# Second layer of a two-layer attention and ffn kernel: TensorE's order within a step, and both smoothing products on VectorE

## What was changed

TensorE's list in the second layer is put into another order: the ffn product (`add_ffn`) comes first in the step, and the turning of the quantised rows (`turn_quant`) comes before the turning of x1 (`turn_x`). The up half's smoothing product moves from GpSimd to VectorE, right behind the gate half's; GpSimd keeps only the copy of the folded tile. The waits that belong to the moved product fall away or move with it.

```diff
--- before.py
+++ after.py
@@ -1323,7 +1323,7 @@
                                                start=(i == 0 and k == 0), stop=(i == 1 and k == IT - 1))
                 ins.then_inc(down_done, 1)
 
-            in_order([(wide_high, 1), (down, 4), (add_ffn, 0), (wide_low, 1), (turn_x, 0), (turn_quant, 2), (gate_or_up(0), 2),
+            in_order([(add_ffn, 0), (wide_high, 1), (down, 4), (wide_low, 1), (turn_quant, 2), (turn_x, 0), (gate_or_up(0), 2),
                       (turn_hidden, 1), (gate_or_up(1), 2), (lora_out, 1), (turn_inter, 3)])
 
         @block.scalar
@@ -1358,7 +1358,6 @@
                 b = n % 2
                 act.wait_ge(base_done, n + 1)
 
-                wait(act, smoothed, n - 1)
                 wait(act, up_smoothed, n - 1)
                 nc.scalar.activation(x2[:, b, :], wide[:, LOW:NARROW], ACT.Copy).then_inc(x2_made, 1)
 
@@ -1482,6 +1481,10 @@
                 dve.wait_ge(x2_made, n + 1)
                 nc.vector.tensor_tensor(smooth[:, b, 0, :], x2[:, b, :], inv_gu[:, 0, :], ALU.mult).then_inc(smoothed, 1)
 
+            def smooth_for_up(n):
+                b = n % 2
+                nc.vector.tensor_tensor(smooth[:, b, 1, :], x2[:, b, :], inv_gu[:, 1, :], ALU.mult).then_inc(up_smoothed, 1)
+
             def peak_x(n):
                 u, b = n % UNROLL, n % 2
                 dve.wait_ge(smoothed, n + 1)
@@ -1567,7 +1570,7 @@
                     .then_inc(result_made, 1)
 
             in_order([
-                (smooth_for_gate, 2), (make_silu, 3), (peak_x, 2), (scale_x, 2), (times_up, 3), (rate_x, 2), (bias_logits, 1), (await_logits, 1),
+                (smooth_for_gate, 2), (smooth_for_up, 2), (make_silu, 3), (peak_x, 2), (scale_x, 2), (times_up, 3), (rate_x, 2), (bias_logits, 1), (await_logits, 1),
                 (clip_inter, 3), (take_best, 1), (await_best, 1), (make_x1, 0), (find_best, 1), (clip_quant, 2), (cast_best, 1), (smooth_inter, 3),
                 (pick, 1), (peak_inter, 3), (add_picks, 1), (step_inter, 3), (gate_hidden, 1), (rate_inter, 3), (round_inter, 3),
                 (quantise_inter, 3), (split_x, 0), (add_down, 4)])
@@ -1583,14 +1586,7 @@
                 wait(pool, ffn_done, n - 1)
                 nc.gpsimd.tensor_copy(folded[:, b, :].unsqueeze(1), keep["folded"][:, bass.ds(n, 1), :]).then_inc(folded_set, 1)
 
-            def smooth_for_up(n):
-                b = n % 2
-                pool.wait_ge(x2_made, n + 1)
-
-                wait(pool, quant_made, n - 1)
-                nc.gpsimd.tensor_tensor(smooth[:, b, 1, :], x2[:, b, :], inv_gu[:, 1, :], ALU.mult).then_inc(up_smoothed, 1)
-
-            in_order([(set_folded, 0), (smooth_for_up, 1)])
+            in_order([(set_folded, 0)])
 
 
 def build_program(nc, io):
```

## What the kernel has to compute

```python
x = x + _L0_ffn_ref(_L0_cond_ref(x, ...), L0_ffn_kernel)         # "x1" in the kernel
x = x + _L1_ffn_ref(_L1_cond_ref(x, ...), ...)

def _L1_cond_ref(x, language_ids, W, Wr, A, B):
    base = einsum('btd,od->bto', x, W)
    logits = einsum('btd,ed->bte', x, Wr) + bias                  # 8 experts
    topw, topi = top_k(logits, 2)
    gates = sum(one_hot(topi, E) * softmax(topw)[..., None], axis=-2)
    h = einsum('btd,erd->bter', x, A)
    return base + 2.0 * einsum('bter,bte,eor->bto', h, gates, B)

def _dynamic_quant(x, inv_smooth):
    xs = x.astype(float32) * inv_smooth                           # the smoothing product
    scale = maximum(max(abs(xs), axis=-1, keepdims=True) / 127.0, 1e-08)
    return clip(round(xs / scale), -127.0, 127.0), scale

def _L1_ffn_ref(x, ...):
    x_flat = x.astype(bfloat16)
    qg, sg = _dynamic_quant(x_flat, inv_gate)
    qu, su = _dynamic_quant(x_flat, inv_up)
    inter = silu(_quant_gemm(qg, sg, w_gate, s_wgate)) * _quant_gemm(qu, su, w_up, s_wup)
    inter = clip(inter, -10, 10).astype(bfloat16)
    qi, si = _dynamic_quant(inter, inv_inter)
    return _quant_gemm(qi, si, w_down, s_wdown)
```

## Where the time went without the edit

| | us |
|---|---|
| median of 3 runs (2230.32 to 2233.02) | 2231.11 |
| the profiled execution, its own time | 2231.58 |
| its span in the profile | 2229.8 |
| second layer, first to last piece of the chain of waits | 2019.56 to 2227.27 |
| one steady step, from one GpSimd smoothing product (2139.02) to the next (2150.42) | 11.40 |
| in the step whose bf16 rows are made at 2104.14 to 2104.74, TensorE starts to turn the quantised rows at | 2110.82 |

### One profiled run, no edit

How to read it: one execution, slowest core, us unless ns; L and a number is a source line. 1 busy time by engine, 2 the same in 40 slices (tenths; PEclk the granted TensorE clock), 3 DMA queues, 4 the chain that set the end, 5 groups by cost and what they waited for, 6 DMA issues and landing times. The chain is left out here.

```text
span 2229.8 us, 49188 instructions
## 1 busy us (share of the span) xinstructions
PE 2116.4 (95%) x14736; PEld 1846.0 (83%) x14736; DVE 1259.7 (56%) x3940; ACT 1150.0 (52%) x2754; POOL 709.8 (32%) x817
## 2 busy tenths in 40 slices
PE   5999998999994899999999999999999999997997
PEld 4888886888883789889888988988988988896775
DVE  5666665666652655555555555555555555553776
ACT  3433334333332566556656556666665655663443
POOL 0666663666665022211222112221222211211111
PEclk7999999999997899999999999999999999999998
DMA  5233334233335888888888888888888878850110
GB/s 181 81 113 113 113 103 156 81 113 113 113 103 178 287 271 265 252 267 273 256 263 270 256 263 277 257 254 273 266 258 263 274 254 263 275 168 25 48 46 35
DMA packets 310586, 430.34 MB, mean 193 GB/s; under 512 B 30785, under 2 KB 229313, under 8 KB 310530
## 3 DMA queue, kind: packets, MB, share of 16 engines
q1 hardware_dynamic: 273522, 295.41, 42.8%
q0 software_dynamic: 36864, 134.23, 17.8%
q10 hardware_dynamic: 144, 0.01, 0.0%
HBM read 374.87 MB, written 54.67 MB: 193 GB/s over the span
## 5 line engine op out<-in xcount | busy, mean ns | idle before, releaser
L1021 PE MATMUL scores<-k_seq,q_seq 128*128 128x288 f32 (+1 forms) x2048 | 562.8, 397 | 35.8 <-DMA k_seq<-in_k_turned 32.1
L1050 PE MATMUL outs<-probs_t,v_seq 128*128 128x128 f32 x4096 | 543.5, 276 | 0.0
L965 ACT ACTIVATE probs_t<-cached_t 128x512 f32<-128x512 f32 x512 | 305.6, 597 | 410.7 <-PE cached_t L1031 410.6
L1050 PEld LDWEIGHTS outs<-probs_t,v_seq 128*128 128x128 f32 x4096 | 497.4, 192 | 1.3
L1021 PEld LDWEIGHTS scores<-k_seq,q_seq 128*128 128x128 f32 x2048 | 351.9, 192 | 97.6 <-DMA k_seq<-in_k_turned 32.3
L923 DVE RECIPROCAL inverse<-total 128x1 f32<-128x1 f32 x512 | 83.8, 164 | 575.8 <-PE scores L1021 575.2
L957 ACT ACTIVATE probs<-scored,top 128x544 f32<-128x544 f32 x512 | 380.3, 743 | 32.1 <-DVE top L917 31.8
L917 DVE CUSTOM_DVE_ANT_0 scored<-scores,mask_rows 128x544 f32<-128x544 f32 x512 | 361.0, 705 | 23.5 <-PE scores L1021 23.5
L1031 PE MATMUL cached_t<-ident,probs 128*128 128x128 f32 x2048 | 308.6, 273 | 0.0
L889 POOL COPY rows_now<-value_rows 128x4 uint32 (+1 forms) x64 | 12.0, 187 | 925.2 <-PE outs L1050 496.1
L1031 PEld LDWEIGHTS cached_t<-ident,probs 128*128 128x128 f32 x2048 | 255.2, 141 | 52.9 <-issue 2.8
(11 more groups left out here) (178 smaller groups left out, 2369.8 us busy)
## 6 DMA issues: line engine op xcount, KB each, us to landing
k_seq<-in_k_turned SPq DMA_DIRECT2D x1024, 128.0 KB
q_kept<-q_out SPq DMA_DIRECT2D x32, 1024.0 KB, 4.3
q_seq<-q_kept SPq DMA_DIRECT2D x64, 512.0 KB
mask_rows<-mask_rows_kept SPq DMA_DIRECT2D x64, 272.0 KB
w_rows<-in_Wq SPq DMA_DIRECT2D x32, 256.0 KB, 4.3
x_rows<-in_x SPq DMA_DIRECT2D x32, 256.0 KB, 2.9
wo_rows<-in_Wo SPq DMA_DIRECT2D x32, 256.0 KB, 3.1
k_kept<-k_out SPq DMA_DIRECT2D x32, 256.0 KB, 4.7
```

The costliest lines, as they stand in the source:

```text
L965: nc.scalar.activation(probs_t[:, unit % 2, 0:CH, :], cached_t[:, :, :], ACT.Copy).then_inc(cached_kept, 1)
L1021: ins = nc.tensor.matmul(scores[:, low:high].rearrange("p (j t) -> p j t", t=PSIZE), q_seq[:, par, h, :], k_seq[:, par, first:last, h, :], ...
L1050: ins = nc.tensor.matmul(outs[:, i, quad * P:(quad + 1) * P], v_seq[:, par, c, h * D:(h + 1) * D], probs_t[:, unit % 2, c, :], start=(c == ...
```

## A guess before measuring

A loop through all engines, not TensorE, was taken to set the second layer's step; 3.1 us over 15 steps, 0.2 in the last tile and 0.8 at the start gave 4.1 us off 2231.1, so 2227.0 us, range 2224.0 to 2231.0.

## On the chip

The kernel needs nearly the same time, 0.14% less.

The changed kernel takes 2229.18 us (median of 22 runs, 2225.67 to 2232.06), the kernel before 2232.66 us beside it: a ratio of 0.9986, 95% interval 0.9979 to 0.9992. The profiled execution has a span of 2224.9 us.

What follows compares the result with a forecast made beforehand.

Steps and rivals of the forecast that it cites:

- What bounds the layer: Second layer, steps of 11.40 us: a loop through all engines, bf16 rows back to bf16 rows, sets the step, not nearly full TensorE.
- both of TensorE's waits: TensorE's waits per second-layer step: 0.56 us for bf16 rows, 0.48 us for turned quantised rows; filling them leaves the loop as long.
- Peak starts 0.21 us earlier, over 15 steps 3.1 us: VectorE in the second layer: without GpSimd's product in the loop, peak starts 0.21 us earlier per step, 3.1 us over 15.
- 0.2 us more in the last tile: Last tile of the second layer: a further 0.2 us saved beside the 3.1 us over 15 steps.
- TensorE will stand idle for about a microsecond: TensorE in a second-layer step: with its old waits filled, it idles about a microsecond before the turned rows instead.
- 0.8 us at the start: Second layer's start: second tile's ffn product moves into idle time; the expert choice then ends last, so 0.8 us is counted.
- the ffn product's place on the chain: Second layer's start: the second tile's ffn product takes 1.37 us on the chain and moves into an idle time.
- The way to a loss: x1's turning before the gate product takes 0.2 to 0.3 us more than the 0.48 us wait it fills: about 2231 to 2232 us.

## Afterwards

### Why the total was right and its terms were not

The main cause of the measured 3.1 us: with both smoothing products on VectorE the loop that sets a step of the second layer no longer waits for GpSimd's product of 1.68 us, and a steady step falls from 11.40 us to 11.27 us. That change alone, with TensorE in its old order, gives nearly the same step (11.28 us, where TensorE, still turning x1 first, comes last by some 0.1 us) and a ratio of 0.9991 (0.9982 to 1.0000), about 2.0 us. Beside it, the layer's start became 2.4 to 2.8 us shorter in two profiles of the changed kernel, and 1.3 us of that went back in one step at half clock.

- **What bounds the layer** was named rightly: a loop from the bf16 rows through smoothing, peak, rounding, turning and the products back to the bf16 rows. With TensorE's new order alone, GpSimd still smoothing and its copy out of the way, the step stayed at 11.41 us and the time at 1.0002 of before, though both of TensorE's waits were filled. With silu and the product with up moved out of the loop on VectorE and nothing taken from TensorE, the step fell to 10.82 us and the kernel took 2220.48 us.
- **"Peak starts 0.21 us earlier, over 15 steps 3.1 us"** was mis-sized. The second product was priced like the first, 0.69 us. It takes 778 ns in the middle of the layer, because GpSimd's copy of the folded rows, set free by the ffn product at the head of the step, runs beside it. In the last four steps there is no copy left, the product takes 684 ns and the step is the forecast 11.17 us; with the copy removed, or with the ffn product put back behind the down product, the steps in the middle are 11.17 us too. The saving is 0.13 us in each of nine steps, nothing in one of 11.41 us, and 0.23 us in each of the last four. All fifteen steps together saved about 2.1 us, not 3.1 us and 0.2 us more in the last tile, the half-clock step left out.
- **"TensorE will stand idle for about a microsecond"** ahead of the turned rows was right for the steady step (1.02 us) and left out the step in which the down product has not begun. There the idle time is 2.0 us, and in both profiles of the changed kernel the clock fell to 1.2 GHz behind it: 12.58 us and 12.55 us for that step, 1.3 us lost. With x1 turned ahead of the quantised rows, which splits that gap, the step was 11.18 us and the kernel took 2227.64 us. Why the clock fell there isn't shown: with TensorE's order alone and no copy, the wait in the same step was 2.15 us and the clock didn't fall.
- **"0.8 us at the start"**, for the second tile's ffn product leaving the chain, was too little. To the first peak it was 18.96 us before, 16.19 us and 16.60 us in the changed kernel. Beyond the ffn product's place on the chain, 1.37 us, TensorE worked without a pause from the first turning of x1, and its clock was back at 2.4 GHz 2.9 us and 3.5 us after that turning began instead of 7.0 us; so the first wide products ran at full clock. The Trainium skill's page "TensorE: Matmul & The Clock Gate", section "What's actually happening", says that the throttled clock is the default and that activity releases it; the start of the changed kernel agrees (0.50, then 1.00 of full speed, without a break in the work). The early return wasn't foreseen, and its cause stays open: in four other profiles with the same order at the start and no pause either, but with GpSimd's copies gone (all, or all but the first), the clock was back only after 5.2 to 5.8 us, and the first peak came after 17.6 to 18.4 us.
- **The way to a loss** that was named, x1's turning delaying the gate product, didn't happen: the gate product starts 1.59 us after the quantised rows are taken up (2120.41 against 2118.82), and with x1's turning put ahead of them again it is 1.59 us as well (2111.56 against 2109.97). The real danger wasn't seen. The new order depends on the move of the smoothing: with the order alone the kernel took 2261.67 us, because the ffn product at the head of the step waits 2.44 us for a copy that stands on GpSimd behind the smoothing product, and the clock falls behind about every second such wait.

So 4.1 us were forecast and 3.1 us (1.8 to 4.7 us by the interval) measured: about 1.2 us less from the loop, 1.6 to 2.0 us more from the start, and 1.3 us lost to the clock. That the total came out right is luck in good part: errors of over 1 us each, in both directions, cancelled.

### What to carry to other kernels

Where a step repeats at a constant length, find the loop that closes on itself and price a change by what it takes off that loop; an engine that is busy for over nine tenths of the step may still not be what sets it, and work put into its waits then only moves them. Before a piece is put at the head of an engine's list, look at what its producer has to finish first on its own list: here one copy behind one product turned a gain into 1.4% loss. And when a product moves to another engine, look at what the old engine will now run at the same moment.

### What the runs showed of the hardware beyond expectation

- VectorE and GpSimd can slow each other: beside a GpSimd copy of 128x128, VectorE's 128x512 product took 778 ns instead of 684 ns, and the copy 0.37 us instead of 0.29 us. The Trainium skill's page "GPSIMD Engine Reference", section "1. Specifications", states that the two share their ways to SBUF and contend when VectorE's instruction has two SBUF inputs, as this product has; these rows agree. It isn't so for every pair, though: in the kernel before, VectorE's product, of the same shapes, ran beside GpSimd's product of 1.68 us for all but its first 0.05 us and took 0.69 us in all sixteen steps. Whether GpSimd's was slowed isn't shown, since no run has it alone.
- TensorE's clock fell to half behind an idle time of 1.97 us and one of 2.00 us, and behind about every second one of 2.4 us, but not behind one of 1.91 us, one of 2.15 us or one of 2.66 us. The length of the idle time alone doesn't tell whether it falls.
- Nor does it tell when the clock comes back. At the layer's start, with the ffn product first and TensorE working without a pause, it came back 2.8 to 3.5 us after x1's first turning began in five profiles and 5.2 to 5.8 us after it in four (those without the copies, or with one copy alone), with idle times of 3.0 to 3.4 us ahead of it in the first and of 3.2 to 4.4 us in the second. What decides stays open; to the first peak the five took 16.2 to 17.0 us and the four 17.6 to 18.4 us, 1.3 us more on the mean.
